# Two attention layers over 64 graphs: the output write behind the scores, one subtraction moved to VectorE, new orders in the drain, an output bias as a product

**Profiler page.** One profiled execution on the slowest core, in us unless ns is written; L12 is line 12 of the kernel. 1 busy time (PEld: TensorE's weight loads), 2 busy tenths in 40 slices (PEclk: granted clock), 3 DMA queues, 4 the chain that ended last, 5 costly groups with the idle time before them and its releaser, 6 DMA issues.

```text
span 1007.5 us, 38534 instructions
## 1 busy us (share of the span) xinstructions
PE 943.3 (94%) x13696; PEld 620.2 (62%) x13696; DVE 856.2 (85%) x4428; ACT 871.3 (86%) x1865; POOL 893.4 (89%) x920
## 2 busy tenths in 40 slices
PE   5899999999999999998889999999999999999865
PEld 2456666666666666665556666666666666666532
DVE  5589999999989999987788988998989998888762
ACT  4599999999999999988888888888888888888761
POOL 3679999999999999989999999999999999999981
PEclk9899999999999999999999999999999999999977
DMA  9159999999999999998799999999999999998985
GB/s 305 39 103 180 190 191 196 200 191 185 196 189 189 186 202 188 185 182 163 152 180 181 184 174 193 184 186 178 179 187 191 185 177 180 167 163 156 160 176 115
DMA packets 510594, 179.00 MB, mean 178 GB/s; under 512 B 458306, under 2 KB 510404, under 8 KB 510404
## 3 DMA queue, kind: packets, MB, share of 16 engines
q1 hardware_dynamic: 510404, 176.56, 92.6%
HBM read 38.08 MB, written 25.17 MB: 63 GB/s over the span
## 4 chain that ended last, share of the span: by engine, by line
PE 38%; ACT 22%; POOL 14%; issue 13%; DVE 6%; DMA 6%; SPq 1%; DVEq 0%; POOLq 0%; ACTq 0%
PE ps_v L920 17%; PE ps_qk L920 11%; ACT scores L557 9%; DMA probsT<-probs 5%; PE ps_o L998 5%; ACT scores L564 5%; ACT probs L578 4%; POOL probs L411 4%; POOL probs L417 4%; POOL scores L398 3%; DVE vals L684 3%; PE ps_s L982 3%; ACT hT L521 2%; PE ps_turn L911 2%; POOL y L423 1%
## 5 line engine op out<-in xcount | busy, mean ns | idle before, releaser
L723 DVE CUSTOM_DVE_ANT_0 scores<-ps_s,bias 128x128 f32<-128x128 f32 x1536 | 342.1, 285 | 1.2 <-issue 0.8
L920 PE MATMUL ps_qk<-hT,w 128*128 128x512 f16 x1152 | 271.2, 381 | 0.0
L557 ACT ACTIVATE scores<-scores,log_top 128x128 f32<-128x128 f32 x768 | 237.3, 392 | 1.4 <-POOL log_top L405 0.2
L417 POOL TENSOR_TENSOR probs<-scores,probs 128x768 f16<-128x768 f32 x128 | 210.6, 1645 | 8.7 <-ACT probs L572 3.5
L411 POOL TENSOR_TENSOR probs<-scores,probs 128x768 f16<-128x768 f32 x128 | 211.1, 1650 | 5.5
L920 PE MATMUL ps_v<-w,hT 128*128 128x384 f16 x1152 | 211.1, 329 | 0.0
L398 POOL TENSOR_TENSOR scores<-scores,top 128x768 f32<-128x768 f32 x128 | 188.2, 1470 | 10.3 <-DVE top L723 10.0
L920 PEld LDWEIGHTS ps_qk<-hT,w 128*128 128x128 f16 x1152 | 113.3, 98 | 123.9 <-issue 2.8
L920 PE MATMUL ps_v<-hT,w 128*128 128x256 f16 x1116 | 142.9, 273 | 17.1 <-DVE vals L684 12.0
L920 PEld LDWEIGHTS ps_v<-w,hT 128*128 128x128 f16 x1152 | 113.5, 99 | 65.7 <-issue 2.7
L998 PE MATMUL ps_o<-vals,probsT 128*128 128x33 f16 x4608 | 137.5, 178 | 14.4 <-DMA probsT<-probs 13.0
(11 more groups left out here) (74 smaller groups left out, 1347.5 us busy)
## 6 DMA issues: line engine op xcount, KB each, us to landing
xin<-in_x_dram SPq DMA_DIRECT2D x64, 192.0 KB, 3.3
x<-y SPq DMA_DIRECT2D x64, 192.0 KB, 3.5
xin<-x SPq DMA_DIRECT2D x64, 192.0 KB, 3.1
out_dram<-y SPq DMA_DIRECT2D x64, 192.0 KB, 3.6
adj_in<-in_adj_dram SPq DMA_DIRECT2D x32, 256.0 KB, 3.8
probsT<-probs SPq DMA_TRANSPOSE x256
scores<-in_L_gnn_Wv_dram SPq DMA_DIRECT2D x2, 576.0 KB, 6.4
scores<-in_L_gnn_Wq_dram SPq DMA_DIRECT2D x2, 576.0 KB, 6.4
```

The source lines that it names most:

```text
L417: nc.gpsimd.tensor_tensor(probs[:, k % 2, 1, SHIFTED:HEADS], scores[:, k % RING, SHIFTED:HEADS], probs[:, k % 2, 0, SHIFTED:HEADS], ALU.su ...
L557: ins = nc.scalar.activation(t, t, ACT.Exp, bias=log_top[:, k % RING, j:j + 1])
L723: ins = nc.vector.tensor_tensor_reduce(scores[:, k % RING, h, :], ps_s[:, j, P * u:P * (u + 1)], bias[:, k // BG % 2, k % BG, :], SCALES[l ...
L920: ins = nc.tensor.matmul(dst, stationary(a, t), moving(b, t), start=(row is None and t == 0 and n == 0), stop=(t == KT - 1 and n == 2))
```

**Starting point.**

| | before |
|---|---|
| median time, us | 1012.57 |
| time of the profiled execution, us | 1009.2 |
| its span, us | 1007.5 |
| TensorE busy | 943.3 us, 94% |
| VectorE busy | 856.2 us, 85% |
| ScalarE busy | 871.3 us, 86% |
| GpSimd busy | 893.4 us, 89% |
| granted TensorE clock from 950 to 975 us, share of full | 0.74 |

**Computes.**

```python
h = relu(layernorm(x))
q, k, v = split(h @ Wq + bq), split(h @ Wk + bk), split(h @ Wv + bv)
s = where(adj > 0, q @ k.T / sqrt(32) + beta * adj, -9e15)
x = x + softmax(s) @ v                                    # layer 0
h = relu(layernorm(x))
q, k, v = split(h @ Wq.T), split(h @ Wk.T), split(h @ Wv.T + bv)
s = q @ k.T / sqrt(384) + adj + adj                       # rows of zeros only: probabilities 0
x = x + (softmax(s) @ v) @ Wo.T + bo                      # layer 1
```

**Modification.**

- VectorE, layer 1: six scores come ahead of the second projection's remainder, and `finish` comes behind the other six.
- The subtraction `values_low` of the first eight graphs of layer 1 moves from GpSimd to VectorE (`values_rest`).
- ScalarE: the two copies of the probabilities' high part become one, in both layers.
- The drain has orders of its own on VectorE, ScalarE, GpSimd and SyncE.
- The output bias of the last twelve graphs is added by a matmul of ones and bias rows ahead of the output product, in place of `add_out_bias` on GpSimd.

```diff
+ON_VECTOR, ROWED_O = GRAPHS + 8, PASSES - 12
@@ sync, step
-                if layer_of(t - LATE) == 1:
+                if layer_of(t - LATE) == 1 and layer_of(t) == 1:
                     turn_attn(t - LATE)
                 if layer_of(t - LOW) is not None:
                     turn_probs(t - LOW, 1, s_lo_first, s_lo_last)
+                if layer_of(t - LATE) == 1 and layer_of(t) is None:
+                    turn_attn(t - LATE)
                 if layer_of(t - EXP) is not None:
-                    turn_probs(t - EXP, 0, s_hi_first, s_hi_last)
+                    turn_probs(t - EXP, 0, s_hi)
@@ gpsimd, step
-                    if layer_of(t - ATTEND) == 1:
+                    if layer_of(t - ATTEND) == 1 and t - ATTEND < ROWED_O:
                         add_out_bias(t - ATTEND)
+                    if exps and layer_of(t) is None:
+                        scaled_tops(t - EXP)
                     if exps:
                         shift(t - EXP)
                     if lows:
                         low_last(t - LOW)
-                    if exps:
+                    if exps and layer_of(t) == 1:
                         scaled_tops(t - EXP)
...
-                    if layer_of(t - 1) == 1:
+                    if layer_of(t - 1) == 1 and not on_vector(t - 1):
                         values_low(t - 1)
@@ scalar
-            def high_last(k):
+            def probs_high(k):
                 act.wait_ge(s_exp_last, k + 1)
+                act.wait_ge(s_exp_first, k + 1)
...
+                nc.scalar.activation(probs[:, k % 2, 0], scores[:, k % RING], ACT.Copy).then_inc(s_hi, 1)
@@ scalar, step
-                    if late == 1:
+                    if late == 1 and layer_of(t) == 1:
                         attn_high(t - LATE)
                     if layer_of(t) == 1:
                         qk_high(t, 1)
-                    if exps:
+                    if exps and layer_of(t) == 1:
                         exp_first(t - EXP)
                         exp_last(t - EXP)
+                    elif exps:
+                        exp_last(t - EXP)
+                        exp_first(t - EXP)
+                    if late == 1 and layer_of(t) is None:
+                        attn_high(t - LATE)
                 if exps:
-                    high_last(t - EXP)
-                    high_first(t - EXP)
+                    probs_high(t - EXP)
@@ vector
+            def values_rest(k):
+                dve.wait_ge(s_v_hi, k + 1)
+                nc.vector.tensor_tensor(vals[:, k // BG % 2, k % BG, 1, :, 0:HD], heads(vals32[:, k % 2, :]),
+                                        vals[:, k // BG % 2, k % BG, 0, :, 0:HD], ALU.subtract).then_inc(s_v_rest, 1)
@@ vector, finish
-                dve.wait_ge(s_xo, k - GRAPHS + 1)
+                if k < ROWED_O:
+                    dve.wait_ge(s_xo, k - GRAPHS + 1)
@@ vector, step
+                elif layer_of(t) is None:
+                    if late == 1:
+                        reciprocals(t - LATE)
+                        guard(t - LATE)
+                        normalise(t - LATE)
+                    if scored:
+                        scores_free(k)
+                        scores_and_tops(k, SHIFTED, HEADS, s_top_last)
+                        scores_and_tops(k, 0, SHIFTED, s_top_first)
+                    if layer_of(t - OUT) == 1:
+                        finish(t - OUT)
+                    if late == 1:
+                        attn_low(t - LATE)
                 else:
...
                     if layer_of(t + STAT) is not None:
                         statistics(t + STAT)
+                    if scored:
+                        scores_free(k)
+                        scores_and_tops(k, 0, SHIFTED, s_top_first)
                     if layer_of(t) == 1:
                         qk_low(t, 1)
                     if layer_of(t + STAT) is not None:
                         aggregate(t + STAT)
+                    if layer_of(t) == 1 and on_vector(t):
+                        values_rest(t)
                     if scored:
-                        scores_free(k)
-                        scores_and_tops(k, 0, SHIFTED, s_top_first)
+                        scores_and_tops(k, SHIFTED, HEADS, s_top_last)
                     if layer_of(t - OUT) == 1:
                         finish(t - OUT)
-                    if scored:
-                        scores_and_tops(k, SHIFTED, HEADS, s_top_last)
@@ tensor, project_out
-                row = None
+                row = bias_rows[:, 1, :] if k >= ROWED_O else None
```

More of the change, by code:

```diff
@@ L69, in two_layers @@
         qk_bias = sb("qk_bias", [P, 2, KT])
-        rows_hi = sb("rows_hi", [P, D], F16)
-        rows_lo = sb("rows_lo", [P, D], F16)
-        bias_rows = sb("bias_rows", [P, D], F16)
+        bias_rows = sb("bias_rows", [P, 2, D], F16)
         v_row = sb("v_row", [P, D])
@@ L147, in two_layers @@
         s_v_lo = sem("s_v_lo")
+        s_v_rest = sem("s_v_rest")
         s_adj = [sem("s_adj0"), sem("s_adj1")]
@@ L160, in two_layers @@
         s_exp_last = sem("s_exp_last")
-        s_hi_first = sem("s_hi_first")
-        s_hi_last = sem("s_hi_last")
+        s_hi = sem("s_hi")
         s_lo_first = sem("s_lo_first")
@@ L190, in rows_of, with on_vector @@
             return xin[:, k // BG % BLOCKS_IN, k % BG, :]
+        def on_vector(k):
+            return k < ON_VECTOR
         def qk_bank(t, j):
@@ L268, in store, with turn_probs @@
                 sp.dma_start(rows_out[layer][at], y[:, k % RING, :]).then_inc(s_store[k % RING], DMA)
[L270 to L275, removed]
+            def turn_probs(k, part, *ready):
+                for split in ready:
+                    sp.wait_ge(split, k + 1)
+                    sp.nop(nofuse=True)
                 if k >= 2:
@@ L313, in _ @@
                 sp.dma_start(dst, src.unsqueeze(0).to_broadcast([P, D])).then_inc(s_small, DMA)
+            for row in (0, HD):
+                sp.dma_start(rows32[row:row + 1, 1, :], o_bias.unsqueeze(0)).then_inc(s_small, DMA)
             load_adj(1)
@@ L346, in _ @@
                                     base=0, pattern=[[1, P]], channel_multiplier=-1).then_inc(s_consts, 1)
-            nc.gpsimd.memset(rows32[:, 0, :], 0.0).then_inc(s_consts, 1)
+            nc.gpsimd.memset(rows32[:, 0:2, :], 0.0).then_inc(s_consts, 1)
             def first_normaliser(k):
@@ L408, in low_first @@
             def low_first(k):
-                pool.wait_ge(s_hi_first, k + 1)
+                pool.wait_ge(s_hi, k + 1)
                 nc.gpsimd.tensor_tensor(probs[:, k % 2, 1, 0:SHIFTED], scores[:, k % RING, 0:SHIFTED],
@@ L414, in low_last @@
             def low_last(k):
-                pool.wait_ge(s_hi_last, k + 1)
+                pool.wait_ge(s_hi, k + 1)
                 nc.gpsimd.tensor_tensor(probs[:, k % 2, 1, SHIFTED:HEADS], scores[:, k % RING, SHIFTED:HEADS],
@@ L450, in _ @@
             weight_low(2)
-            pool.wait_ge(s_small, 3 * DMA)
+            pool.wait_ge(s_small, 5 * DMA)
             nc.gpsimd.tensor_scalar(beta_col[:, :], beta_col[:, :], 1.0 / SCALES[0], 0.0, ALU.mult, ALU.add) \
@@ L680, in values_low @@
                     dve.wait_ge(s_v, k + 1)
-                    if layer_of(k - 2) == 1:
-                        dve.wait_ge(s_v_lo, k - 1 - GRAPHS)
+                    if layer_of(k - 2) == 1 and on_vector(k - 2):
+                        dve.wait_ge(s_v_rest, k - 1 - GRAPHS)
+                    elif layer_of(k - 2) == 1:
+                        dve.wait_ge(s_v_lo, k - 1 - ON_VECTOR)
                     nc.vector.tensor_tensor(vals32[:, k % 2, :], ps_v[:, 0:D], v_row[:, :], ALU.add).then_inc(s_vals, 1)
@@ L807, in _ @@
             dve.wait_ge(s_v_row, 2 * DMA)
-            nc.vector.tensor_scalar(bias_rows[:, :], rows32[:, 0, :], WSCALE, None, ALU.mult).then_inc(s_rows, 1)
+            nc.vector.tensor_scalar(bias_rows[:, 0, :], rows32[:, 0, :], WSCALE, None, ALU.mult).then_inc(s_rows, 1)
             dve.wait_ge(s_rows, 2)
             low = slice(HD, HD + 1)
-            nc.vector.scalar_tensor_tensor(bias_rows[low, :], rows32[low, 0, :], WSCALE, bias_rows[low, :],
+            nc.vector.scalar_tensor_tensor(bias_rows[low, 0, :], rows32[low, 0, :], WSCALE, bias_rows[low, 0, :],
                                            ALU.mult, ALU.subtract).then_inc(s_rows, 1)
@@ L823, in scale_late @@
             def scale_late():
-                dve.wait_ge(s_small, 3 * DMA)
+                dve.wait_ge(s_small, 5 * DMA)
                 nc.vector.tensor_scalar(v_row[:, :], v_row[:, :], WSCALE, None, ALU.mult).then_inc(s_qk_bias, 1)
@@ L829, in scale_late @@
                     .then_inc(s_all_equal, 1)
+                nc.vector.tensor_scalar(bias_rows[:, 1, :], rows32[:, 1, :], WSCALE, None, ALU.mult).then_inc(s_rows, 1)
+                dve.wait_ge(s_rows, 4)
+                nc.vector.scalar_tensor_tensor(bias_rows[low, 1, :], rows32[low, 1, :], WSCALE, bias_rows[low, 1, :],
```

(11 more changed lines are left out.)

**Outcome.** The kernel now needs 1.3% more time.

The changed kernel takes 1022.81 us in the median (1021.07 to 1024.76, 6 runs), the kernel before 1012.5 us (1008.18 to 1014.45, 6 runs). The ratio is 1.0127, with a 95% interval of 1.0104 to 1.0149: 10.3 us slower. The two profiled executions lie 13.8 us apart, 1021.3 us of span against 1007.5 us.

A forecast was written before the change was run, and what follows sets the result against it. The prediction took TensorE to set the pace in layer 1, a chain through ScalarE and VectorE the boundary, and a closed ring the drain. Sum: 1012.6 + 9 - 1 + 9, about 1029 us; range 1015 to 1037 us.

The forecast's parts named there:

- The y write behind the second half of the scores: Layer 1: y ends later, TensorE starts 0.35 to 0.4 us late; 0.2 us a step over 46 steps, +9 us.
- What sets the step of layer 1: Layer 1, middle step of 7.97 us: TensorE sets the pace, its projection restarting as soon as bank ps_qk is free.
- The layer boundary and the subtraction that leaves GpSimd: Layer boundary: GpSimd full, but TensorE waits 1.27 us for vals in 7.71 us steps; moving 0.89 us subtraction gains about nothing.
- The joined copy on ScalarE: ScalarE: joining two copies into one may give 1 us.
- The ring in the drain: Drain: out product, y, remainder, transpose, next out product close a ring, 7.35 us a step; +9 us over eight steps.
- The relief of GpSimd in the drain: Drain: relieving GpSimd of 1 us a graph can't shorten the closed ring.
- The bias product: Drain: the added bias product puts 0.33 us into each step of the closed ring.
- The rival: Steady delay swallowed; in drain GpSimd's relief and uninterrupted scores outweigh ring, 7.2 us steps falling to 6: 1006 us; chance 0.1.

**Why the prediction was right, and what in it was off.**

The kernel became 10.3 us slower (1022.8 against 1012.5 us) because two new orders on VectorE each closed a ring, a chain of waits that comes back to its own start one step later. In layer 1 the y write (`finish`) moved behind the last scores, and the next projection on TensorE waits for y, as y frees its bank; through ScalarE's copies and VectorE's own work the delay comes back to y, 8.12 us a step. In the drain the remainder of the attention stands behind y, and its transpose, the out product and the next y wait for it in turn, 6.83 us a step and 7.48 us at the end. With only the y write put back between the halves of the scores the kernel took 1015.8 us; with only the attention's remainder put ahead of y in the drain 1012.9 us; with both 1006.6 us. The kernel before took 1009.1 us on the chip of these runs, so the ratios are 1.0074, 1.0035 and 0.9971, against 1.0127 for the whole change.

- **The y write behind the second half of the scores.** The prediction saw that y frees the bank of the next projection, had 0.93 us to spare, and moves 1.27 us. It put the step at 0.2 us more and the stage at 9 us. Measured, a step went from 7.97 to 8.12 us and 45 steps took 7.5 us more. The mechanism is right. The place of y itself costs 0.23 us a step (7.89 us with it undone), as 0.08 us is saved elsewhere in the change.
- **What sets the step of layer 1.** The prediction said that TensorE sets the pace. That reading was not right. The chain that ended last shows a ring of 7.97 us from one second projection (706.80 us) over ScalarE's exponentials and copies and VectorE's `vals` to the next (714.77 us), and TensorE was free 0.10 us before that (its scores end at 714.67 us). The forecast of the y delay did not need it.
- **The layer boundary and the subtraction that leaves GpSimd.** The prediction gave it nothing, although GpSimd was full there, because TensorE waited for a chain through ScalarE and VectorE. The first y of layer 1 started at 519.16 us before and 519.22 us after, but that the sum did not move is luck: ten steps from the start of layer 1 took 77.24 us after and 78.60 us before, 1.4 us less, and layer 0 took 0.7 us more. The step there went from 7.71 to 7.62 us, which is the 0.09 us of the joined copy. Where the prediction says that the chain does not run through the subtraction, the chain that ended last in the kernel before shows otherwise. It stays on GpSimd from 433 to 511 us, the subtraction (`vals`) in it, and leaves by a transpose for which the attention product waited (start us, us, what):

```profile
503.89 0.64 POOL vals L440
...
509.13 1.65 POOL probs L411
...
510.94 5.49 DMA probsT<-probs
...
516.48 1.07 PE ps_o L998 x36
```

The step of that wait took 8.53 us and is 8.12 us after the change (7.88 or 7.89 us with y put back). So the move can be worth some tenths of a microsecond in this step; no run has the subtraction back on GpSimd alone.
- **The joined copy on ScalarE.** It was put at 1 us. Two starts in a row show it: from the first of the two copies to the next operation, 1.48 us (710.98 to 712.46) before and 1.39 us (714.41 to 715.80) after, 0.09 us a step. Both copies stood in the ring of 7.97 us, so this fits the 7.89 us step of the kernel with y put back, though no run has the two copies back alone. Behind the y ring it gains nothing in the 45 steps. Free of that ring it would be some 4 us, but with y put back 45 steps took 358.65 us against 358.83 us before, as steps of up to 9.01 us came in, in which TensorE waited for a transpose of the probabilities (0.96 us in the longest).
- **The ring in the drain.** The prediction wrote it down piece by piece and came to 7.35 us a step, 59 us against 50 us for eight steps. It is there, at 6.83 us a step, and 7.48 us in the last two; the eight steps took 56.3 us against 49.3 us, 7.0 us more. The ninth, the first of the drain, which it left out, became 0.9 us shorter, so nine steps took 62.92 us against 56.88 us. The term was too large by 3 us in all. The largest part of this is the out product: its clock was low for the whole product only in the last two steps, and it took 2.24 to 2.26 us in the four before, where 2.84 us had been assumed.
- **The relief of GpSimd in the drain.** The prediction said that it can't shorten the ring, and it does not. But with the ring opened, nine steps took 53.11 us, 3.8 us less than before (55.01 us, 1.9 us less, with y put back as well), so other parts of the drain's change are worth something that the ring hides. Which part it is, was not separated.
- **The bias product.** It was put at 0.33 us a step. With the bias of the last twelve graphs back on GpSimd the drain's nine steps took 61.54 us, 1.4 us less, 0.15 us a step; the whole kernel took 1022.59 us, no change that its four runs could show.

The forecast total, whose terms add up to 1029.6 us, was 6.8 us too high. The terms account for 3.5 us: 1.5 us in layer 1 and 3 us in the drain, less 1 us for the joined copy, which brought nothing to the total. The rest is, within 0.3 us, that the terms rest on profiled executions, which lie 13.8 us apart, while the medians lie 10.3 us apart. The time lies in the range, and the way was the one forecast. The rival, that the steady delay is swallowed and GpSimd's relief wins, did not come true while the two orders stood.

How long an operation of GpSimd takes is best read from starts. The Trainium skill, Perfetto Trace Analysis, GPSIMD Engine Instruction, says to time its instructions by the spacing of their starts and not by the printed span. The trace of the changed kernel agrees in kind: two subtractions in a row start at 957.56 and 959.17 us, 1.61 us apart, while the first is printed with 1.66 us.

**What to carry to other kernels.**

Before an operation is moved down in an engine's program, look for who waits for it in the next step, and follow the wait until it comes back to the same engine: a delay that closes a ring is paid in each step, here 0.23 us in each common step, 7.7 us over 45 steps. In the drain of the changed kernel the latencies set the time (from 976 to 1018 us VectorE, ScalarE and GpSimd are busy for 13.7, 8.1 and 10.5 of 42.2 us); there, the operation that starts a transfer (the attention's remainder, 0.56 us, ahead of a 2.8 us transpose) comes ahead of the one that must wait for the last product. A saving elsewhere can only be judged with the ring opened, and then the next limit shows, here the transposes of the probabilities: the same kernel was 1.3% slower or 0.3% faster by the order of two lines in two places.

**What the runs showed of the hardware.**

A product ahead of other products was nearly free where the clock rose within the products behind it, and cost its full time where the clock stayed low. Windows of the changed kernel and then of the kernel with the bias on GpSimd, each over one out product (window, length, busy time of the engines, granted TensorE clock, DMA share, GB/s):

```profile
993.92:994.92 1.00, 0.99 (x4) 0.49 (x5) 0.00 (x0) 0.00 (x0) 0.00 (x0) 0.50 1.47 84
994.92:995.92 1.00, 1.00 (x5) 0.48 (x4) 0.00 (x0) 0.00 (x0) 0.00 (x0) 0.54 0.97 216
995.92:996.66 0.74, 0.73 (x5) 0.21 (x3) 0.00 (x0) 0.00 (x0) 0.00 (x0) 1.00 1.14 357
1007.56:1009.50 1.94, 1.94 (x7) 0.93 (x8) 0.00 (x0) 0.00 (x0) 0.00 (x0) 0.50 0.05 16
1009.50:1010.95 1.45, 1.44 (x5) 0.41 (x3) 0.00 (x0) 0.00 (x0) 0.00 (x0) 0.50 0.00 0
```

```profile
994.40:995.40 1.00, 1.00 (x4) 0.49 (x5) 0.00 (x0) 0.00 (x0) 0.00 (x0) 0.50 2.70 215
995.40:996.40 1.00, 1.00 (x5) 0.49 (x4) 0.00 (x0) 0.00 (x0) 0.00 (x0) 0.50 0.29 7
996.40:997.10 0.70, 0.66 (x4) 0.15 (x2) 0.00 (x0) 0.00 (x0) 0.00 (x0) 0.92 0.77 170
```

With the bias product, TensorE's clock went from half (1.2 GHz) to full (2.4 GHz) within the product, and its last 0.74 us ran at full speed. Without it the clock rose later in the product, so the nine matmuls took 0.4 us more, and the two sums are nearly equal. From 1007.56 us on, behind an idle time of 4.09 us, the clock stayed at half for the whole product, and the bias product cost its full 0.3 us. The Trainium skill, TensorE: Matmul & The Clock Gate, What's actually happening, describes this gate and its two levels: half rate when idle, full rate when busy. The granted clock of these rows agrees, 0.50 and 1.00, and the values between are means over a window in which it changed.
